# Group 0 loaded in three pieces, small loads on ScalarE's queue, odd taps' low parts on GpSimd, all engines reordered

## The diff under test

The load of group 0 is cut into three (x^T with adj, then x, then adj^T), each with its own semaphore. The loads of w0, mask, rows and vecs are issued by ScalarE. The low parts of the odd taps' filters (`ODD_A`, `ODD_B`) are computed by GpSimd instead of VectorE. The call lists of TensorE, ScalarE, VectorE and GpSimd are new; of them the starts are shown, the rest has the same calls in another order.

```diff
-FIRST_OF_SUMS = SUM_A
+FIRST_ON_POOL = ODD_A
...
+        s_first = {XT: s_first_scores, ADJ: s_first_scores, X: s_first_x, ADJT: s_first_adjt}
...
-            eng.wait_ge(s_in[g], 16)
+            eng.wait_ge(s_in[g] if g else s_first[kind], 16)
...
+            def load_part(g, first, last):
+                sp.dma_start(inputs[:, g, first:last + 1, :].rearrange("p k c -> p (k c)"),
+                             inputs_d[g * P:(g + 1) * P, first * W:(last + 1) * W]).then_inc(s_first[last], 16)
...
-            sp.dma_start(mask_row, mask_d).then_inc(s_mask_in, 16)
-            sp.dma_start(rows_in[:, :], rows_d).then_inc(s_rows_in, 16)
-            sp.dma_start(w0[:, :], w0_d).then_inc(s_w0, 16)
-            load(0)
+            load_part(0, XT, ADJ)
+            load_part(0, X, X)
+            load_part(0, ADJT, ADJT)
             sp.dma_start(matrices[:, 0:4 * P], matrices_d[:, 0:4 * P]).then_inc(s_matrices, 16)
             sp.dma_start(staging[:, 0:U_IH_CONV * P], conv_d).then_inc(s_conv_w, 16)
-            sp.dma_start(vecs[:, :], vecs_d).then_inc(s_vecs, 16)
...
-            spread_mask(0); spread_mask(1); spread_mask(2); spread_rows(); spread_mask(3); interp(0, 2); interp(2, 4)
-            scores(0, 2); scores(2, 4); turn_prob(0, 2); attend(0, 2); turn_prob(2, 4); attend(2, 4); interp(4, 8)
-            aggregate(0, 2); aggregate(2, 4); weigh1(0, 2); weigh1(2, 4); scores(4, 8); interp(8, 12); turn_x2(0)
+            interp(0, 2); interp(2, 4); scores(0, 2); spread_mask(0); scores(2, 4); spread_mask(1); turn_prob(0, 2)
+            spread_mask(2); attend(0, 2); turn_prob(2, 4); spread_rows(); attend(2, 4); spread_mask(3); aggregate(0, 2)
+            aggregate(2, 4); weigh1(0, 2); weigh1(2, 4); interp(4, 8); scores(4, 8); centred_weights(); turn_x2(0)
...
+            def fetch():
+
+                act.dma_start(w0[:, :], w0_d).then_inc(s_w0, 16)
+                act.dma_start(mask_row, mask_d).then_inc(s_mask_in, 16)
+                act.dma_start(rows_in[:, :], rows_d).then_inc(s_rows_in, 16)
+                act.dma_start(vecs[:, :], vecs_d).then_inc(s_vecs, 16)
...
-            take_mask(0); take_mask(1); take_inter(0, 2); take_mask(2); take_inter(2, 4); exps(0, 2); take_probT(0, 2)
-            high_parts(CONV1); exps(2, 4); high_parts(EVEN_A); take_probT(2, 4); take_rows(); high_parts(EVEN_B)
-            high_parts(ODD_A); high_parts(ODD_B); take_mask(3); take_agg(0, 2); take_inter(4, 8); take_agg(2, 4)
+            fetch(); take_inter(0, 2); take_mask(0); take_inter(2, 4); exps(0, 2); take_probT(0, 2); exps(2, 4)
+            take_probT(2, 4); take_mask(1); take_mask(2); take_rows(); high_parts(CONV1); high_parts(EVEN_A)
+            take_mask(3); high_parts(EVEN_B); take_agg(0, 2); take_agg(2, 4); take_inter(4, 8); high_parts(ODD_A)
...
-            masked_keys(); centre_matrix(); logits(0, 2); logits(2, 4); degrees(0); low_parts(CONV1); residual0(0, 2)
-            low_parts(EVEN_A); residual0(2, 4); moments(0, 0, 2); moments(0, 2, 4); norm0(0, 2); norm0(2, 4)
+            masked_keys(); logits(0, 2); logits(2, 4); residual0(0, 2); residual0(2, 4); moments(0, 0, 2)
+            moments(0, 2, 4); norm0(0, 2); norm0(2, 4); residual1(0, 2); residual1(2, 4); moments(1, 0, 2)
...
-            root_norm(1, 0, 2); root_norm(1, 2, 4); tap_sums(SUM_A); tap_sums(SUM_B); distance_rows(0)
-            root_norm(0, 4, 8); low_parts(SUM_A); low_sum(0); bias_x1(4, 8); root_norm(0, 8, 12); low_parts(SUM_B)
+            tap_sums(SUM_A); tap_sums(SUM_B); root_norm(1, 0, 2); root_norm(1, 2, 4); distance_rows(0); low_parts(ODD_A)
+            low_parts(ODD_B); low_parts(SUM_A); root_norm(0, 4, 8); low_parts(SUM_B); low_sum(0); low_parts(GATES_A)
```

More of the change, by code:

```diff
@@ L220, in four_gnn_layers @@
         s_in = [sem(f"s_in{g}") for g in range(GROUPS)]
+        s_first_scores, s_first_x, s_first_adjt = sem("s_first_scores"), sem("s_first_x"), sem("s_first_adjt")
+        s_first = {XT: s_first_scores, ADJ: s_first_scores, X: s_first_x, ADJT: s_first_adjt}
         s_mask_in, s_rows_in, s_w_se = sem("s_mask_in"), sem("s_rows_in"), sem("s_w_se")
@@ L322, in inside, with loaded @@
             return tile[:, :, :, PAD // 2:PAD // 2 + PHASE]
-        def loaded(eng, g):
-            eng.wait_ge(s_in[g], 16)
+        def loaded(eng, kind, g):
+            eng.wait_ge(s_in[g] if g else s_first[kind], 16)
         def units(tile, i):
@@ L335, in split_ready @@
             eng.wait_ge(s_whi, i + 1)
-            if i < FIRST_OF_SUMS:
+            if i < FIRST_ON_POOL:
                 eng.wait_ge(s_wlo, i + 1)
             else:
-                eng.wait_ge(s_wlo_pool, i - FIRST_OF_SUMS + 1)
+                eng.wait_ge(s_wlo_pool, i - FIRST_ON_POOL + 1)
         def free(eng, sema, value):
@@ L402, in interp @@
                     pe.wait_ge(s_w0, 16)
-                loaded(pe, a // Q)
+                loaded(pe, XT, a // Q)
                 free(pe, s_res0, front(earlier(bank0, FRONT, a)))
@@ L425, in attend @@
             def attend(a, b):
-                loaded(pe, a // Q)
+                loaded(pe, X, a // Q)
                 pe.wait_ge(s_probT, front(b))
@@ L433, in aggregate @@
             def aggregate(a, b):
-                loaded(pe, a // Q)
+                loaded(pe, ADJT, a // Q)
                 free(pe, s_res1, front(earlier(bank1, FRONT, a)))
@@ L620, in aggregate3 @@
                 mm.then_inc(s_out3ps, 1)
-            spread_mask(0); spread_mask(1); spread_mask(2); spread_rows(); spread_mask(3); interp(0, 2); interp(2, 4)
-            scores(0, 2); scores(2, 4); turn_prob(0, 2); attend(0, 2); turn_prob(2, 4); attend(2, 4); interp(4, 8)
-            aggregate(0, 2); aggregate(2, 4); weigh1(0, 2); weigh1(2, 4); scores(4, 8); interp(8, 12); turn_x2(0)
-            centred_weights(); scores(8, 12); turn_prob(4, 8); conv1(0); attend(4, 8); message(0); taps(0, 0, 4)
@@ L627, in _ @@
[L627 to L636, removed]
@@ L637, in _ @@
-            pass_messages(3); weigh3(8, 12); gates_x(12, 14); aggregate3(8, 12); gates_nmp(12, 14); gates_conv(12, 14)
+            interp(0, 2); interp(2, 4); scores(0, 2); spread_mask(0); scores(2, 4); spread_mask(1); turn_prob(0, 2)
+            spread_mask(2); attend(0, 2); turn_prob(2, 4); spread_rows(); attend(2, 4); spread_mask(3); aggregate(0, 2)
+            aggregate(2, 4); weigh1(0, 2); weigh1(2, 4); interp(4, 8); scores(4, 8); centred_weights(); turn_x2(0)
+            interp(8, 12); conv1(0); scores(8, 12); message(0); turn_prob(4, 8); taps(0, 0, 4); attend(4, 8); turn_v(0)
@@ new lines, in _ @@
+            taps(0, 4, 6); taps(0, 6, 10); distance(0); turn_prob(8, 12); taps(0, 10, 16); attend(8, 12)
+            pass_messages(0); aggregate(4, 8); interp(12, 16); weigh1(4, 8); taps(0, 16, 26); aggregate(8, 12)
+            gates_x(0, 4); turn_x2(1); gates_nmp(0, 4); conv1(1); scores(12, 16); gates_conv(0, 4); taps(1, 0, 2)
+            taps(1, 2, 4); weigh1(8, 12); message(1); taps(1, 4, 12); turn_prob(12, 16); turn_v(1); taps(1, 12, 18)
+            distance(1); taps(1, 18, 22); turn_y(0, 4); attend(12, 16); pass_messages(1); taps(1, 22, 26); gates_x(4, 8)
@@ new lines, in _ @@
+            turn_x2(2); gates_nmp(4, 8); aggregate(12, 16); conv1(2); gates_conv(4, 8); weigh1(12, 16); weigh3(0, 4)
+            message(2); taps(2, 0, 6); taps(2, 6, 10); taps(2, 10, 12); turn_v(2); taps(2, 12, 16); aggregate3(0, 4)
+            distance(2); taps(2, 16, 20); taps(2, 20, 26); turn_y(4, 8); pass_messages(2); gates_x(8, 12); turn_x2(3)
+            gates_nmp(8, 12); conv1(3); gates_conv(8, 12); weigh3(4, 8); taps(3, 0, 4); taps(3, 4, 8); aggregate3(4, 8)
+            message(3); taps(3, 8, 16); turn_y(8, 12); turn_v(3); taps(3, 16, 20); distance(3); taps(3, 20, 26)
@@ L638, in _ @@
+            pass_messages(3); weigh3(8, 12); gates_x(12, 14); gates_nmp(12, 14); aggregate3(8, 12); gates_conv(12, 14)
             gates_x(14, 16); gates_nmp(14, 16); gates_conv(14, 16); turn_y(12, 14); weigh3(12, 14); turn_y(14, 16)
@@ L799, in norm3 @@
                 apply(3, x4, res3, a, b, s_x4)
-            take_mask(0); take_mask(1); take_inter(0, 2); take_mask(2); take_inter(2, 4); exps(0, 2); take_probT(0, 2)
-            high_parts(CONV1); exps(2, 4); high_parts(EVEN_A); take_probT(2, 4); take_rows(); high_parts(EVEN_B)
-            high_parts(ODD_A); high_parts(ODD_B); take_mask(3); take_agg(0, 2); take_inter(4, 8); take_agg(2, 4)
-            take_inter(8, 12); take_x2T(0); exps(4, 8); take_probT(4, 8); shift_x2T(0); take_h1(0); exps(8, 12)
@@ L806, in _ @@
[L806 to L815, removed]
@@ L816, in _ @@
-            gate_r(12, 14); gate_z(12, 14); take_gh(14, 16); gate_n(12, 14); gate_r(14, 16); gate_z(14, 16)
-            gate_n(14, 16); norm2(12, 14); norm3(8, 12); norm2(14, 16); norm3(12, 14)
+            fetch(); take_inter(0, 2); take_mask(0); take_inter(2, 4); exps(0, 2); take_probT(0, 2); exps(2, 4)
```

(72 more changed lines are left out.)

## The program it belongs to

```python
def _L0_gnn_ref(matrix, mask, adj, W):
    intermediate = jnp.einsum('bsh,hd->bsd', matrix, W)
    similarities = jnp.einsum('bsd,btd->bst', intermediate, matrix) * adj
    masked = jnp.where(mask[:, None, :].astype(bool), similarities, NEG_INF)
    return jnp.einsum('bst,bth->bsh', jax.nn.softmax(masked, axis=-1), matrix)
# _L1: adj @ (x @ weight) + bias
# _L2: h = relu(bn(conv1(x^T))); x_conv = relu(bn(conv2(h, 17 taps)) + x^T)
#      s = x @ w_se^T + b_se; A = exp(-|s_i - s_j|^2) * adj; x_nmp = A @ relu(x @ w_msg^T + b_msg)
#      a GRU cell with the input [x_conv, x_nmp] and the state x
# _L3: relu(D^-1/2 adj D^-1/2 (x @ W^T + b))
x = _layernorm(x + _L0_gnn_ref(x, nodemask, adj, L0_gnn_W), axis=-1)
x = _layernorm(x + _L1_gnn_ref(x, adj, ...), axis=-1)
x = _layernorm(x + _L2_gnn_ref(x, adj, ...), axis=-1)
x = _layernorm(x + _L3_gnn_ref(x, adj, ...), axis=-1)
```

## Where the time went without the edit

| what | value |
|---|---|
| time, median of 3 | 152.72 us (152.17 to 153.31) |
| profiled execution: its own time / span of its slowest core | 152.62 / 150.8 us |
| mean granted clock of TensorE, all cores | 0.917 to 0.954 |
| busy: PE / DVE / ACT / POOL | 125.7 / 95.6 / 82.1 / 81.8 us |
| chain that ended last, by engine | PE 55%, issue 14%, POOL 12%, DVE 6%, ACT 6%, DMA 5% |
| load of w0, 64 KB, issue to landing | 2.1 us |

### Its profile

The page is one execution under the profiler, slowest core; times in us unless marked ns, Lnnn a source line. Parts: engine busy times, 40 slices in busy tenths (PEclk is TensorE's granted clock), DMA queues, the critical chain, the costliest instruction groups (busy, mean ns, idle before and its releaser), DMA issues.

```text
span 150.8 us, 2702 instructions; the slowest of 8 cores (148.8 to 150.8 us)
## 1 busy us (share of the span) xinstructions
PE 125.7 (83%) x805; PEld 110.1 (73%) x805; DVE 95.6 (63%) x332; ACT 82.1 (54%) x189; POOL 81.8 (54%) x159
## 2 busy tenths in 40 slices
PE   0876789469999999999999999999999999992510
PEld 0444538248988998889998889998879998981400
DVE  3106767685789756746983587854548666687561
ACT  3224913176587498946058882465688058550702
POOL 8100754740475957097669818747345876424523
PEclk9999999995999999999999999999999999999655
DMA  2899993000000000000000000000001000100012
GB/s 35 240 293 273 342 338 152 2 0 0 9 0 0 0 4 0 2 0 4 0 0 0 0 4 0 0 0 4 4 0 70 2 0 4 70 0 0 2 70 70
DMA packets 2178, 7.52 MB, mean 50 GB/s; under 512 B 498, under 2 KB 883, under 8 KB 1523
## 3 DMA queue, kind: packets, MB, share of 16 engines
q1 hardware_dynamic: 2164, 7.36, 15.1%
HBM read 6.31 MB, written 1.05 MB: 49 GB/s over the span
## 4 chain that ended last, share of the span: by engine, by line
PE 55%; issue 14%; POOL 12%; DVE 6%; ACT 6%; DMA 5%; SPq 1%; DVEq 0%; POOLq 0%
POOL rstd L1160 5%; DMA inputs<-in_inputs 5%; PE ps_n L381 4%; PE ps_n L383 4%; PE ps_n L382 4%; PE ps_r L381 4%; PE ps_r L383 3%; PE ps_r L382 3%; PE ps L441 3%; PE ps L487 2%; ACT x L781 2%; PE ps L448 2%; PE ps L430 1%; DVE logit L896 1%; PE ps L407 1%
## 5 line engine op out<-in xcount | busy, mean ns | idle before, releaser
L1160 POOL TENSOR_TENSOR rstd<-var,half 128x4 f32<-128x4 f32 (+1 forms) x20 | 19.0, 951 | 20.6 <-DVE var L856 19.0
L381 PE MATMUL ps_n<-h_hi,w_hi 128*128 128x256 f32 x72 | 21.1, 293 | 0.0
L383 PE MATMUL ps_n<-h_hi,w_lo 128*128 128x256 f32 x72 | 20.5, 285 | 0.0
L382 PE MATMUL ps_n<-h_lo,w_hi 128*128 128x256 f32 x72 | 20.5, 285 | 0.0
L781 ACT ACTIVATE x<-res,shift,rstd 128x128 f32<-128x128 f32 x38 | 15.7, 487 | 5.4 <-POOL shift L1166 5.2
L381 PEld LDWEIGHTS ps_n<-h_hi,w_hi 128*128 128x128 f32 x72 | 13.7, 190 | 0.5 <-issue 0.4
L382 PEld LDWEIGHTS ps_n<-h_lo,w_hi 128*128 128x128 f32 x72 | 13.6, 189 | 0.2
L383 PEld LDWEIGHTS ps_n<-h_hi,w_lo 128*128 128x128 f32 x72 | 13.6, 189 | 0.0
L1188 POOL TENSOR_TENSOR h_lo<-h,h_hi 128x512 fp32r<-128x512 f32 x3 | 3.9, 1309 | 13.2 <-ACT h_hi L715 13.2
L841 DVE BATCH_NORM_STATS2 stats<-res 128x6 f32<-128x128 f32 x48 | 10.7, 281 | 0.4
L381 PE MATMUL ps_r<-h_hi,w_hi 128*128 128x264 f32 x32 | 10.0, 311 | 0.4 <-DVE w_lo L833 0.4
(11 more groups left out here) (267 smaller groups left out, 406.3 us busy)
## 6 DMA issues: line engine op xcount, KB each, us to landing
inputs<-in_inputs SPq DMA_DIRECT2D x4, 1024.0 KB, 14.5
staging<-in_conv SPq DMA_DIRECT2D x1, 1152.0 KB, 11.9
out<-x SPq DMA_DIRECT2D x3, 256.0 KB, 2.0
staging<-in_gates SPq DMA_DIRECT2D x1, 576.0 KB, 14.1
matrices<-in_matrices SPq DMA_DIRECT2D x1, 256.0 KB, 8.1
out<-x SPq DMA_DIRECT2D x2, 128.0 KB, 1.8
w<-in_w SPq DMA_DIRECT2D x1, 64.0 KB, 2.1
inputs<-in_mask SPq DMA_DIRECT2D x1, 8.0 KB
```

What stands on the lines that cost most here:

```text
L381: pe.matmul(ps, wh, hi, start=start, stop=False)
L382: pe.matmul(ps, wh, lo, start=False, stop=False)
L383: return pe.matmul(ps, wl, hi, start=False, stop=stop)
L1160: pool.tensor_tensor(rstd[i][:, c], var[i][:, c], half[:, 0:b - a], ALU.pow).then_inc(s_rstd[i], 1)
```

## A guess before measuring

The prediction took TensorE to bound the kernel, so only the ends could gain: 152.7 us less 3.7 us won at the start plus 1.3 us lost to mask and row products gives 150.3 us, range 147.8 to 153.2.

## Timing with the edit

Change in run time: -0.32%.

The changed kernel takes 152.31 us (median of 20 runs, 151.94 to 152.72) against 152.91 us for the kernel before in the same session: a ratio of 0.9968, 95% interval 0.9955 to 0.9982. It is faster, by 0.3%, about 0.5 us, where 2.4 us were forecast. The ratio is taken over the fast runs, which leaves out one run of 162.26 us of the kernel before.

The account below looks back on a forecast made before the run.

Parts of the forecast that it names:

- TensorE is full in the middle, so the start reaches the end: From 40 to 80 us TensorE is busy 39.59 of 40 us, so gains can come only at the two ends.
- the tail stays as it was: At the end, 2.45 us of TensorE work in 11 us, the chain through GpSimd's root, norm and store is kept almost unchanged.
- The first 512 KB take 4.4 us, so 3.7 us are won: At the start, the first piece, issued at 0.73 us, lands at about 5.2 instead of 8.94 us: 3.7 us earlier.
- The masks cost 1.3 us, the rest fits into gaps: Behind the first product, 3.55 us of mask and row products fill 3.19 us idle from 12 to 20 us; 1.3 us lost.
- New stalls, one for each group, as the way to the other side: In the full stretch, TensorE waits once per group: four waits of 1.2 us, giving 155.1 us; chance of slower 0.14.
- The identity matrix arrives at about 9.4 us and just doesn't bind: Before the first transposes, forecast from 9.9 us, the matrix they need arrives at about 9.4 instead of 10.49 us.

## Looking back

### Why the forecast of 150.3 us missed

The change loads group 0 in three pieces, puts the small loads on ScalarE's queue, computes the odd taps' low parts on GpSimd, and orders all engines anew. The outcome was 152.31 us after 152.91, a ratio of 0.9968 (0.9955 to 0.9982); the forecast was 150.3 us, as 3.7 us won at the start less 1.3 us lost.

**The main cause.** The change starts the first real product 2.0 us earlier (mean of the eight cores: 8.9 to 6.9 us), and gives more than that back at once, because the products that widen the mask and the bias rows now stand inside the first softmax chain. From the first product to the first aggregate product (layer 1's product with adj, the first work behind that chain) the kernel takes 14.9 us instead of 12.0. Two kernels that differ in nothing but the place of these products and of ScalarE's copies of them show the size; both have the small loads back on SyncE's queue ahead of the pieces. With the products inside the chain it took 153.04 us, with three of the four mask products ahead of the first real product and the rest behind the attention products 150.33 us. That is 2.7 us. Neither half of the change gains alone: the new loads with the old lists took 154.89 us, as the mask now lands late and its first product starts only at 8.6 us, ahead of all others; the new lists with the old loads took 154.23 us.

**TensorE is full in the middle, so the start reaches the end: right.** Those two kernels, with the same first product (7.6 us), differ by 2.8 us at the first aggregate, by 2.8 us at the last tap (the last filter of the convolution) and by 2.7 us in the time. That the tail stays as it was also held.

**The first 512 KB take 4.4 us, so 3.7 us are won: the first of two steps that failed.** The piece took 5.3 to 6.7 us on the eight cores of the changed kernel, 5.9 us in the mean, and w0, issued beside it, 5.5 to 6.9 us, so both landed at about 6.8 us instead of 5.2. My line through two loads (64 KB in 2.1 us, 1,024 KB in 7.08 us) had no term for the loads issued right behind the piece. By the page the changed kernel had moved (55 + 197) GB/s x 3.76 us = 950 KB in the first two slices, by 7.5 us, while the piece and all small loads are about 600 KB: a third of the transfer had gone to what stood behind. With the small loads back on SyncE's queue and the mask products ahead the piece took 5.6 us in the mean, and 4.7 us when the later loads were held back until it had landed; so most of the excess is this sharing, and 0.3 us the estimate itself. The start was worth 2.0 us instead of 3.7. In the time, with the new order kept, the three pieces were worth 1.2 us (154.23 us with group 0 in one load, 153.04 us in three pieces), and the small loads on ScalarE's queue 0.7 us more (152.31 us).

The Trainium skill says this of the queues, in DMA: Bandwidth & Descriptors, section "Issuing engines are not separate DMA queues": transfers of several issuing engines run on the same 16 DMA engines and interleave, and issuing from several only saves the sequencer's time. The traces agree: w0 (64 KB), issued by SyncE ahead of all large loads, took 2.1 us, and 6.9 us from ScalarE's queue beside the pieces; what ScalarE's queue brought was the issue time, the piece leaving at 0.73 instead of 1.86 us.

**The masks cost 1.3 us, the rest fits into gaps: the second step that failed.** I read 3.19 us of idle TensorE between 12 and 20 us as room. It is the waiting time of one chain that goes from engine to engine, and a product put there runs, in the order of the list, ahead of the next link. The changed kernel's chain of waits has the mask's products with 0.74, 0.72 and 0.72 us, the rows product with 1.59 us and a mask copy on ScalarE with 0.60 us as links of their own. Their cost is 2.7 us, twice my term. One gap was real, behind the last attention product: the rows product and the last mask product, put there, left the chain.

**The rest of the order: a gain that the sum didn't have.** From the first aggregate to the last tap, every kernel with the new lists takes 100.8 us in the mean of its cores, and every kernel with the old ones 102.1 to 102.4 us. This 1.5 us hid one of the two misses. My terms were 3.7 - 1.3 = 2.4 us; measured were 2.0 - 3.0 + 1.5 = 0.5 us, so start and masks each missed by 1.7 us. That the new order with the old loads cost 1.4 us (154.23 us), near my 1.3, is luck: it is about 2.9 us lost to the masks less the 1.5 us.

Where the 1.5 us arise the traces show in part. Between 32 and 40 us the slowest core before had the granted clock at 0.83 and 0.74, so it spent part of it at 1.2 GHz, after four microseconds in which TensorE was busy for 2.53; the changed kernel's slowest core has 1.00 there. Windows of the kernel before, then of the changed one (us, then busy us of PE, PEld, DVE, ACT and POOL, then the granted clock):

```profile
32.00:36.00 4.00, 3.08 (x13) 2.24 (x14) 2.83 (x16) 3.29 (x10) 0.01 (x1) 0.83 0.00 0
36.00:40.00 4.00, 4.00 (x27) 4.00 (x27) 2.14 (x8) 1.75 (x8) 0.75 (x4) 0.74 0.02 4
```

```profile
32.00:36.00 4.00, 3.54 (x21) 2.56 (x20) 3.37 (x13) 3.10 (x8) 0.00 (x0) 1.00 0.00 0
36.00:40.00 4.00, 3.82 (x28) 3.21 (x29) 3.01 (x17) 3.54 (x11) 2.83 (x10) 1.00 0.02 6
```

From 28 to 40 us the clock is 0.72 to 0.86 on all eight cores before and 1.00 on all eight of the changed kernel. The kernel with the new loads and the old lists has both kinds of cores in one execution, here core 3 and core 5:

```profile
28.00:40.00 12.00, 8.41 (x43) 6.04 (x43) 8.77 (x36) 5.92 (x15) 4.63 (x8) 0.90 0.00 1
28.00:40.00 12.00, 8.62 (x50) 6.05 (x49) 8.76 (x36) 5.93 (x15) 4.63 (x8) 1.00 0.00 1
```

Its two cores at 1.00 take 101.7 us and 101.6 us from the first aggregate to the last tap, its six others 102.4 to 102.9 us. So of the 1.5 us some 0.9 us are there at the full clock (101.7 to 100.8 us), and some 0.6 us come with the lower one (102.3 to 101.7 us). Which calls bring the 0.9 us stays open; the odd taps' low parts on GpSimd weren't tried alone.

**New stalls, one for each group, as the way to the other side: didn't happen.** TensorE is busy 39.99 of the 40 us from 40 to 80 us, 0.4 us more than before.

**The identity matrix arrives at about 9.4 us and just doesn't bind: it didn't bind, but it came later.** The changed kernel issues the matrices at 2.10 us, only 0.23 us earlier than before, as the three pieces stand ahead of them, and they take 8.9 us, so they land at about 11.0 us. The lines of the timeline and of the table of DMA issues:

```profile
2.10 0.56 SPq L363 DMA_DIRECT2D matrices<-in_matrices  x1
```

```profile
matrices<-in_matrices SPq DMA_DIRECT2D x1, 256.0 KB, 8.9
```

The transposes start at 14.1 us, directly behind a mask product, and wait for no load. Had they been ready at 9.9 us, as I forecast, they would have waited about 1.1 us for the matrix (an estimate from these two lines). Where the later loads were held back, they waited 4.6 us for it, and that kernel took 154.41 us though its first product was the earliest of all.

### What to carry to other kernels

Idle time of an engine inside a chain is not room: a call put there costs nothing only if the next link is still waiting when it ends, so price it with the chain of waits, and put work that needs little data ahead of the chain, where the engine waits for a load anyway. A load cut into pieces doesn't arrive in proportion to its first piece, as the loads behind it take their share; count the bytes moved by then. And look in every engine's list for a call that waits for a later load and stands ahead of the calls that the piece feeds: with the three pieces in the old lists, which have two such calls, the kernel took 152.76 us against 153.08, no clear difference.

### What the hardware showed unexpectedly

TensorE's first products run at half speed, though the clock column doesn't say so. On the slowest core of the changed kernel the same product, with the granted clock given as 1.00 for both windows (8 to 12 and 20 to 30 us), takes 1.06 us for four and then 1.16 us for eight:

```profile
9.49 1.06 PE L417 MATMUL ps<-inputs,inter 128*128 128x128 f32 x4
...
28.16 1.16 PE L417 MATMUL ps_z<-inputs,inter 128*128 128x128 f32 x8 [0.69 <-ACT inter L675]
```

The products start 0.21 us apart in the first line and 0.11 us apart in the second, except for its first pair. At the end of the same kernel, where the clock column reads 0.50 (140 to 151 us), four products of this shape take 1.22 us, as four did at 12.24 us:

```profile
140.80 1.22 PE L623 MATMUL ps_n<-lin_d,inputs 128*128 128x128 f32 x4 [3.32 <-DVE lin_d L1057]
```

So the first products run at 1.2 GHz, and the 1.00 of the first window is no measured grant. On this core they keep the lower speed until 26.1 us. The Trainium skill, in TensorE: Matmul & The Clock Gate, section "What's actually happening", has the lower level as the default that activity releases; by the durations this trace agrees. On the slowest cores the first mask product, moved from before the first load into the softmax chain, has nearly the same duration in both places (0.76 us before, 0.79 us now), so it finds the lower level in both.

The cores don't all do this at the same time. On core 3 of the changed kernel the products have the higher speed from about 10 us to 13.0 us, after which the clock column reads 0.50 until 26.7 us:

```profile
10.88 0.71 PE L417 MATMUL ps_r<-inputs,inter 128*128 128x128 f32 x4 [0.96 <-ACT inter L675]
```

These are the four products that take 1.22 us on core 1. Cores 2 and 3 take 13.9 us from the first product to the first aggregate, the six others 15.3 us, though all run the same list.

The cores don't start alike either. In the kernel before, the first product starts between 8.1 and 9.8 us. In a kernel with the first piece alone in the queue until it had landed, the eight starts lie between 6.5 and 7.0 us.
